# Attention kernel, second batch row: diagonal blocks packed by 32 queries in place of 64

**Profile.** One profiled execution on the slowest core, in us unless ns is written; L12 is line 12 of the kernel. 1 busy time (PEld: TensorE's weight loads), 2 busy tenths in 40 slices (PEclk: granted clock), 3 DMA queues, 4 the chain that ended last, 5 costly groups with the idle time before them and its releaser, 6 DMA issues.

```text
span 292.6 us, 9780 instructions
## 1 busy us (share of the span) xinstructions
PE 260.2 (89%) x4164; PEld 165.1 (56%) x4186; DVE 186.5 (64%) x482; ACT 254.0 (87%) x180; POOL 153.1 (52%) x243
## 2 busy tenths in 40 slices
PE   8887799999999899899989999999897888968965
PEld 7654455566555445454556676666555555635653
DVE  1799979536626696597577479575886548234313
ACT  1435778999999999999999999999999999999940
POOL 5635374974874815707778780952046300661640
PEclk9999999999999999999999999999999999999977
DMA  5800000000000004605031450000044100001121
GB/s 170 287 21 0 2 11 7 8 2 4 2 7 2 0 2 92 85 18 97 2 73 25 76 102 19 2 2 2 2 77 94 20 2 2 2 2 74 75 108 36
DMA packets 25422, 11.82 MB, mean 40 GB/s; under 512 B 21858, under 2 KB 24100, under 8 KB 25380
## 3 DMA queue, kind: packets, MB, share of 16 engines
q1 hardware_dynamic: 24804, 10.88, 16.0%
q10 hardware_dynamic: 576, 0.33, 0.4%
HBM read 3.34 MB, written 2.10 MB: 19 GB/s over the span
## 4 chain that ended last, share of the span: by engine, by line
ACT 61%; PE 23%; issue 8%; DVE 4%; DMA 1%; ACTq 1%; POOL 0%
ACT probs L695 31%; ACT probs L677 23%; ACT probs L691 7%; PE oacc L804 3%; PE bank L919 2%; PE scores L745 2%; PE scores L751 2%; PE scores L767 2%; PE scores L755 2%; DMA xs<-x 1%; PE scores L759 1%; PE scores L773 1%; PE oacc L807 1%; PE bank L854 1%; PE oacc L815 1%
## 5 line engine op out<-in xcount | busy, mean ns | idle before, releaser
L677 ACT ACTIVATE probs<-probs 128x2048 f32<-128x2048 f32 (+1 forms) x72 | 131.8, 1838 | 0.0
L695 ACT ACTIVATE probs<-scores 128x2048 f32<-128x2048 f32 (+1 forms) x54 | 98.3, 1821 | 11.1 <-PE scores L759 6.9
L804 PE MATMUL oacc<-probs,val 128*32 128x128 f32 x1792 | 61.2, 278 | 2.3 <-ACT probs L677 2.3
L804 PEld LDWEIGHTS oacc<-probs,val 128*32 128x32 f32 x1792 | 46.2, 110 | 29.3 <-issue 25.2
L767 PE MATMUL scores<-qT,kB 128*128 128x512 bf16 x90 | 26.1, 381 | 11.9 <-ACT probs L695 7.7
L745 PE MATMUL scores<-qT,kT 32*128 32x512 f32 x224 | 31.9, 640 | 3.6 <-ACT probs L695 3.3
L691 ACT ACTIVATE probs<-scores 128x1024 f32<-128x1024 f32 (+1 forms) x36 | 32.7, 974 | 1.6 <-PE scores L782 1.0
L639 POOL TENSOR_TENSOR big<-chosen,delta 128x256 f32<-128x256 bf16 x16 | 9.3, 614 | 29.3 <-DVE delta L1354 29.3
L919 PE MATMUL bank<-wo_sb,yT 128*128 128x256 f32 x64 | 19.2, 426 | 0.6 <-DVE yT L1256 0.6
L540 POOL TENSOR_TENSOR rot<-raw,tab 128x512 f32<-128x512 f32 (+3 forms) x18 | 15.0, 854 | 7.6 <-DVE combos L1110 6.7
L527 POOL TENSOR_TENSOR sq<-raw 128x640 f32<-128x640 f32 x6 | 7.5, 1254 | 21.2 <-DVE raw L1179 11.3
(11 more groups left out here) (186 smaller groups left out, 519.2 us busy)
## 6 DMA issues: line engine op xcount, KB each, us to landing
xs<-x SPq DMA_DIRECT2D x3, 512.0 KB, 4.9
out<-xs SPq DMA_DIRECT2D x3, 512.0 KB, 2.7
xs<-x SPq DMA_DIRECT2D x2, 256.0 KB, 4.6
val_low<-val SPq DMA_DIRECT2D x16, 32.0 KB, 1.8
out<-xs SPq DMA_DIRECT2D x4, 128.0 KB, 2.2
wproj_sb<-wproj SPq DMA_DIRECT2D x1, 384.0 KB, 4.7
wo_sb<-wo SPq DMA_DIRECT2D x1, 256.0 KB, 4.8
vec<-vectors SPq DMA_DIRECT2D x1, 136.0 KB, 6.5
```

What stands on the lines that cost most here:

```text
L677: nc.scalar.activation(pr, pr, ACT.Exp, scale=SOFT_CAP).then_inc(exp_done, 1)
L695: nc.scalar.activation(pr, sc, ACT.Tanh, scale=SCORE_SCALE).then_inc(tanh_done, 2)
L804: last = nc.tensor.matmul(acc, val[:, kt, g, :], probs[:, u % PRING, R * g + r, :], start=False, stop=(u == LAST[s]), skip_group_check=True)
```

**Timings so far.**

| what | value |
|---|---|
| time, median of 3 runs | 293.28 us (291.68 to 295.76) |
| the profiled execution: its own time, its span | 294.13 us, 292.6 us |
| TensorE busy (PE) | 260.2 us, 89% |
| ScalarE busy (ACT) | 254.0 us, 87% |
| VectorE busy (DVE) | 186.5 us, 64% |
| GpSimd busy (POOL) | 153.1 us, 52% |
| chain that ended last, by engine | ACT 61%, PE 23%, issue 8% |

**Task.**

```python
x = L0_attn_x                                    # (2, 1024, 256) float32
xn = _layernorm(x)
# attention: 16 query heads, 4 key/value heads, head size 16
q, k, v = rope(rmsnorm(xn @ Wq.T)), rope(rmsnorm(xn @ Wk.T)), xn @ Wv.T
att = jnp.einsum('bhqd,bhkd->bhqk', q, k) / math.sqrt(16)
att = jnp.where(causal, att, -jnp.inf)
att = 50.0 * jnp.tanh(att / 50.0)                # a masked score becomes -50, not -inf
att = jax.nn.softmax(att)                        # over all 1024 keys
attn = (att @ v).reshape(b, t, 256) @ Wo.T + bo
return x + attn + ffn(xn)                        # ffn: a routed spline layer on 2048 tokens
```

**Modification.** Only in the second batch row (s >= 8), the 128 queries of a diagonal unit are cut by 32. Per group of four heads a bank now holds: the last 32 queries with 128 keys (128 columns); queries 64 to 95 with 96 keys, whose free 32 partitions take the first 32 queries with their 32 keys (128 columns); and queries 32 to 63 with 64 keys, two heads sharing the partitions (64 columns). That makes 320 columns a group, 1280 in all, in place of 1536. Tanh and exp run over these. The masks, the correction matrix of the second batch row (`masked_fine`) and a copy of the values of the first 32 keys at partitions 96 to 127 (`val_top`, one more DMA per tile) go with it. Score instructions of a diagonal unit go from 16 to 24 (4 masks among both), value products from 32 to 64. The first batch row stays as it was, and so does the order of tasks.

```diff
@@ -79,6 +79,8 @@
 PRING = 4
 HALF = P // 2
 PACK = R * HALF + R // 2 * HALF
+QUARTER = P // 4
+FINE = 2 * R * QUARTER + R // 2 * QUARTER
 QRING = 4
 LAG = 3
 ORING = 4
...
         idb = sb("idb", [P, P], bf16)
         masked = sb("masked", [P, P])
-        causal_bf = sb("causal_bf", [P, PACK], bf16)
+        causal_bf = sb("causal_bf", [P, PACK + FINE], bf16)
         zeros = sb("zeros", [P, P])
...
@@ -270,6 +272,8 @@
         val = sb("val", [P, NT, G, VW])
         val_low = sb("val_low", [P, NT, G, VW])
         masked_high = sb("masked_high", [P, P])
+        masked_fine = sb("masked_fine", [P, P])
+        val_top = sb("val_top", [P, NT - DIRECT, G, VW])
         suffix = sb("suffix", [P, B, TB, G, D + 1])
 
         probs = sb("probs", [P, PRING, H, P])
...
                     bank[:, :, R * HALF:PACK].rearrange("p g (r q) -> p g r q", q=HALF))
 
+        def quartered(t):
+
+
+            bank = t.rearrange("p (g r) q -> p g (r q)", g=G)
+            cuts = (0, R * QUARTER, 2 * R * QUARTER, FINE)
+            return [bank[:, :, c0:c1].rearrange("p g (r q) -> p g r q", q=QUARTER) for c0, c1 in zip(cuts, cuts[1:])]
+
         def used(t, u):
 
             if UNITS[u][1] < UNITS[u][0] % TB:
                 return t
-            return t.rearrange("p (g r) q -> p g (r q)", g=G)[:, :, 0:PACK]
+            return t.rearrange("p (g r) q -> p g (r q)", g=G)[:, :, 0:PACK if UNITS[u][0] < DIRECT else FINE]
+
+        def values_there(t):
+
+            return 16 * (t + max(0, t - DIRECT))
 
         block = ctx.enter_context(nc.Block())
 
                 projected(sp, t)
                 if t:
-                    sp.wait_ge(val_moved, 16 * t)
+                    sp.wait_ge(val_moved, values_there(t))
                 sp.dma_start(val_low[HALF:P, t], val[0:HALF, t]).then_inc(val_moved, 16)
                 if t < DIRECT:
                     continue
+                sp.dma_start(val_top[P - QUARTER:P, t - DIRECT], val[0:QUARTER, t]).then_inc(val_moved, 16)
                 sp.wait_ge(combos_ready, t - DIRECT + 1)
                 if t > DIRECT:
                     sp.wait_ge(turned, moved(t - 1))
             nc.gpsimd.memset(masked_high[HALF:P, 0:HALF], MASKED).then_inc(const_ready, 1)
             pool.wait_ge(const_ready, 3)
+            nc.gpsimd.memset(masked_fine[:], 0.0).then_inc(fine_ready, 1)
+            pool.wait_ge(fine_ready, 1)
+            nc.gpsimd.memset(masked_fine[HALF:P, 0:HALF], MASKED).then_inc(fine_ready, 1)
+            nc.gpsimd.memset(masked_fine[QUARTER:HALF, 0:QUARTER], MASKED).then_inc(fine_ready, 1)
+            pool.wait_ge(fine_ready, 3)
+            nc.gpsimd.memset(masked_fine[P - QUARTER:P, HALF:P - QUARTER], MASKED).then_inc(fine_ready, 1)
+            pool.wait_ge(fine_ready, 4)
             chain = [1]
...
@@ -767,20 +791,27 @@
                             last = nc.tensor.matmul(scores[:, R * g:R * g + R, :], kB[:, kt, g, :],
                                                     qB[:, s % QRING, R * g:R * g + R, :], start=True, stop=True)
                     else:
-                        hi, lo = packed(scores[:])
+                        last_q, third_q, second_q = quartered(scores[:])
                         bank = scores[:].rearrange("p (g r) q -> p g (r q)", g=G)
                         for g in groups:
-                            nc.tensor.matmul(bank[:, g, 0:PACK], idb[:], causal_bf[:], start=True, stop=False,
+                            nc.tensor.matmul(bank[:, g, 0:FINE], idb[:], causal_bf[:, PACK:PACK + FINE], start=True, stop=False,
                                              skip_group_check=True)
                         crossed_in()
                         for g in groups:
-                            nc.tensor.matmul(hi[:, g], kB[:, kt, g, :], qB[:, s % QRING, R * g:R * g + R, HALF:P],
+                            q = qB[:, s % QRING, R * g:R * g + R]
+                            nc.tensor.matmul(last_q[:, g], kB[:, kt, g, :], q[:, :, P - QUARTER:P],
+                                             start=False, stop=False, skip_group_check=True)
+                            nc.tensor.matmul(third_q[0:P - QUARTER, g], kB[:, kt, g, 0:P - QUARTER], q[:, :, HALF:P - QUARTER],
+                                             start=False, stop=False, skip_group_check=True)
+                        for g in groups:
+                            nc.tensor.matmul(third_q[P - QUARTER:P, g], kB[:, kt, g, 0:QUARTER],
+                                             qB[:, s % QRING, R * g:R * g + R, 0:QUARTER],
                                              start=False, stop=False, skip_group_check=True)
                         for g in groups:
                             for k in range(2):
                                 h = R * g + R // 2 * k
-                                last = nc.tensor.matmul(lo[HALF * k:HALF * k + HALF, g], kB[:, kt, g, 0:HALF],
-                                                        qB[:, s % QRING, h:h + R // 2, 0:HALF], start=False, stop=True,
+                                last = nc.tensor.matmul(second_q[HALF * k:HALF * k + HALF, g], kB[:, kt, g, 0:HALF],
+                                                        qB[:, s % QRING, h:h + R // 2, QUARTER:HALF], start=False, stop=True,
                                                         skip_group_check=True)
                 last.then_inc(scores_ready, 2 if s < DIRECT else 1)
 
@@ -789,32 +820,52 @@
                 kt = s - s % TB + kb
                 pe.wait_ge(exp_done, u + 1)
                 if kb == s % TB:
-                    pe.wait_ge(val_moved, 16 * s + 16)
+                    pe.wait_ge(val_moved, values_there(s + 1))
                 if u == FIRST[s] and s >= 2:
                     pe.wait_ge(oacc_read, s - 1)
                 if u == 0:
                     pe.wait_ge(const_ready, 3)
                 projected(pe, kt)
-                hi, lo = packed(probs[:, u % PRING])
-                for g in range(G):
-                    for r in range(R):
-
-                        acc = oacc[VW * r:VW * r + VW, s % 2, P * g:P * g + P]
-                        if kb < s % TB:
-                            last = nc.tensor.matmul(acc, val[:, kt, g, :], probs[:, u % PRING, R * g + r, :],
-                                                    start=False, stop=(u == LAST[s]), skip_group_check=True)
-                        else:
-                            nc.tensor.matmul(acc[:, HALF:P], val[:, kt, g, :], hi[:, g, r],
-                                             start=(g == 0), stop=(u == LAST[s]), skip_group_check=True)
-                if kb == s % TB:
+
+                def each():
                     for g in range(G):
                         for r in range(R):
-                            k = r // (R // 2)
-                            part = slice(HALF * k, HALF * k + HALF)
-                            v = val_low[part, kt, g, :] if k else val[part, kt, g, :]
-                            last = nc.tensor.matmul(oacc[VW * r:VW * r + VW, s % 2, P * g:P * g + HALF],
-                                                    v, lo[part, g, r % (R // 2)],
-                                                    start=False, stop=(u == LAST[s]), skip_group_check=True)
+                            yield g, r, oacc[VW * r:VW * r + VW, s % 2, P * g:P * g + P]
+
+                done = u == LAST[s]
+                if kb < s % TB:
+                    for g, r, acc in each():
+                        last = nc.tensor.matmul(acc, val[:, kt, g, :], probs[:, u % PRING, R * g + r, :],
+                                                start=False, stop=done, skip_group_check=True)
+                elif s < DIRECT:
+                    hi, lo = packed(probs[:, u % PRING])
+                    for g, r, acc in each():
+                        nc.tensor.matmul(acc[:, HALF:P], val[:, kt, g, :], hi[:, g, r],
+                                         start=(g == 0), stop=done, skip_group_check=True)
+                    for g, r, acc in each():
+                        k = r // (R // 2)
+                        part = slice(HALF * k, HALF * k + HALF)
+                        v = val_low[part, kt, g, :] if k else val[part, kt, g, :]
+                        last = nc.tensor.matmul(acc[:, 0:HALF], v, lo[part, g, r % (R // 2)],
+                                                start=False, stop=done, skip_group_check=True)
+                else:
+                    last_q, third_q, second_q = quartered(probs[:, u % PRING])
+                    for g, r, acc in each():
+                        nc.tensor.matmul(acc[:, P - QUARTER:P], val[:, kt, g, :], last_q[:, g, r],
+                                         start=(g == 0), stop=done, skip_group_check=True)
+                    for g, r, acc in each():
+                        nc.tensor.matmul(acc[:, HALF:P - QUARTER], val[0:P - QUARTER, kt, g, :], third_q[0:P - QUARTER, g, r],
+                                         start=False, stop=done, skip_group_check=True)
```

(24 more changed lines are left out.)

**Estimate beforehand.** TensorE was taken to bound the early units, ScalarE the stretch from 254 us. Products +3.2 us, about 1.2 us absorbed, then +2.0 - 1.3 = +0.7 us: 294.0 us, 8 times in 10 between 290.9 and 297.6.

**Outcome.** New time over old: 1.0162, so slower.

| | before | changed |
|---|---|---|
| time, median | 293.39 us (4 runs, 291.68 to 295.76) | 298.52 us (4 runs, 297.23 to 300.47) |
| ratio | 1 | 1.0162, 95% interval 1.0109 to 1.0216 |
| profiled execution: time, span | 294.13, 292.6 us | 300.47, 298.7 us |
| TensorE busy | 260.2 us | 267.2 us |
| ScalarE busy | 254.0 us | 251.9 us |

The account below looks back on a forecast made before the run.

Parts of the forecast that it names:

- TensorE sets the pace from 151 to about 209 us: In the five early diagonal units (row tiles 8 to 12) ScalarE's saving, 0.44 us a unit, only becomes its own waiting.
- The added product time: Diagonal value products: four 32-column sets replace two of 64, +0.3 to +1.16 us a unit, taken as +0.65; five units +3.2 us.
- The scores, said to balance within 0.15 us: Diagonal score pieces: less mask and fewer columns for the last piece offset another 32-row piece, within 0.15 us.
- short waits: TensorE's idle moments in the five early units: about 1.2 us of the added 3.2 us fits there, leaving +2.0 us.
- The three late units keep ScalarE's 1.3 us: Three changed diagonal units after about 200 us, where TensorE has room, surely keep ScalarE's saving: 1.3 us.
- The way to 299 us: All eight diagonal units lose: 8 x 1.16 us less 3.5 us gives 299 us; slower by over 2% had chance 0.07.

**Why the prediction was wrong.**

The prediction was 294.0 us, 290.9 to 297.6; measured were 298.52 us, 5.1 us above the kernel before. The main cause is that TensorE, which sets the pace in the early units, got more to do and ran out of instructions as well: its program became denser in the diagonal units than its instructions arrive, so that it stood still for want of them. In the traced execution, from the first changed unit to the last tanh, the loss was 5.98 us: 1.84 us are one gap in TensorE's stream in the second changed unit, about 1.7 us, an estimate, the half clock that was granted from 171.5 to 174.9 us (3.40 us of work that takes half as long at full clock), and the rest, some 2.4 us, mostly the added time of the products and scores. In two kernels with 128 more instructions at the head of TensorE's program, and all work behind the head unchanged, the gap was 0.64 us in one kernel and 1.09 us in another, there was no half clock, and the loss over the same stretch was 2.71 and 3.46 us.

Point by point:

- *TensorE sets the pace from 151 to about 209 us, so ScalarE's saving is worth nothing there.* Right as far as the runs can tell. With tanh and exp left at 1536 columns and all of TensorE's new work the kernel took 299.66 us against 298.52 for the whole change, and with ScalarE's saving alone (3.55 us less work) it took 292.03 us against 293.29 for before.
- *The added product time is 0.65 us a unit, +3.2 us in the five early units.* The mechanism was right and the figure a little high. Four sets of 32 columns took 1.47 us where the two sets of 64 columns took 1.16, which is the low end of 0.3 to 1.16. The scores, said to balance within 0.15 us, cost more than that: half a unit's scores take 0.89 us (162.95 to 163.84) where they took 0.77 (162.07 to 162.84), so 0.24 a unit. Together 0.55 us, five times 2.7 us.
- *About 1.2 us of that fits into short waits.* This was too much. In the two kernels with 128 more instructions at the head, where the large gap was down to 0.64 us and to 1.09 us, the stretch still grew by 2.71 and 3.46 us. Less the gap that is 2.1 and 2.4 us, against 2.7 us of products and scores less the 0.4 us that the late units gave back, so next to nothing was absorbed.
- *The three late units keep ScalarE's 1.3 us.* This step failed. From the tanh of unit 51, the first of these three, to the last tanh the changed kernel takes 68.76 us (213.38 to 282.14) and before 69.12, 0.36 us less; with ScalarE's cut alone it takes 68.35, 0.77 less. The exp of a diagonal unit runs while TensorE makes the next scores, and it was already about as short as that. ScalarE in the changed kernel, then before, around the exp of unit 51:

```profile
216.60 1.88 ACT L719 ACTIVATE probs<-scores 128x2048 f32<-128x2048 f32 x1
218.38 1.26 ACT L701 ACTIVATE probs<-probs 128x1280 f32<-128x1280 f32 x1
219.69 1.88 ACT L719 ACTIVATE probs<-scores 128x2048 f32<-128x2048 f32 x1
```

```profile
209.81 1.90 ACT L695 ACTIVATE probs<-scores 128x2048 f32<-128x2048 f32 x1
211.56 1.52 ACT L677 ACTIVATE probs<-probs 128x1536 f32<-128x1536 f32 x1
212.94 1.92 ACT L695 ACTIVATE probs<-scores 128x2048 f32<-128x2048 f32 x1
```

  The exp is 0.26 us shorter, but from tanh to tanh there are 3.09 us where there were 3.13.
- *What the prediction left out: how fast instructions come.* Of the steps that failed this one cost most: it priced the 576 added matmul records and as many weight loads by their time in the array only and put their supply at nothing. TensorE's instructions arrive in blocks of 256, each as one packet of 16 KB on a DMA queue. A diagonal's value products now are 256 instructions in 1.47 us; before they were 128 in 1.16. In the changed kernel the block that was entered at 164.95 us was used up at 167.9; its successor's packet ran from 167.58 to 168.54 and TensorE went on at 169.75, 4.8 us after the entry. With the finer packing only in the last three tiles, and idle DMA engines, a block entered at 260.3 us was used up at 262.6, and TensorE went on at 264.3, 4.0 us after. In all eight gaps of the seven kernels that have one, the place is a whole multiple of 256 instructions from the others, the block ahead was used up in 1.8 to 2.9 us, and the next was in use 3.7 to 6.1 us after that entry: its packet began 0.8 to 3.7 us after the entry, and 2.2 to 2.9 us lie between its start and the first instruction. The density alone doesn't do it: the changed kernel used up three other blocks in 2.5 to 2.7 us without a gap, as the next packet had begun by the time they were entered or 0.04 us later. In the kernel before no block in this stretch was used up in less than 3.4 us. The Trainium skill, in "Runtime: NRT & Kernel Launch", section "Instruction fetch mechanics", says that the sequencer fetches the next block of 16 KiB over its own DMA queue while it runs the current one, and calls the cost mostly hidden. The 16 KB blocks are in this trace (38 packets, 0.62 MB); that the cost is hidden holds for the kernel before, where no pause in the value products that waits for nothing in the profile is over 0.2 us, and not for the kernels with the finer packing, with gaps of 0.64 to 3.01 us.
- *The way to 299 us, eight times the full floor of 0.58 us a set less ScalarE's saving.* This rival of the prediction came near the measured time, but not by its mechanism: the sets of 32 columns took 0.30 to 0.39 us.

That product time alone can't carry the loss is shown by the split. With the finer packing in the first two of the eight units the kernel took 298.24 us (1.0148 times before, interval 1.0083 to 1.0213); the traced stretch grew by 3.15 us, of which one gap is 1.86 us. With the other six it took 300.45 us (1.0190, 1.0076 to 1.0304), with gaps of 3.01 and 1.61 us at places where the full change has none; of 6.41 us growth these are 4.62. Both traces also have about 1.1 us ahead of all changed units, behind a half clock at 33 us, so their whole times can't be put down to the packing alone. In the last three tiles alone the kernel took 293.07 us and no difference could be measured; its trace has a gap of 1.72 us and a half clock there.

What stays open: why a packet begins late. In three of the eight gaps, those of 1.84, 1.86 and 3.01 us, it began as a transposing DMA ended that had held all 16 engines (in the changed kernel from 164.9 to 167.5 us); in three more such a DMA was under way; in the two others, of 1.72 and 1.61 us, the DMA engines were idle. Moving that DMA alone was not tried. Nor is it shown that the gap brings the half clock: one came with or behind the gap in four kernels, and none followed it in the kernel with tiles 8 and 9 alone, nor in the two where it was 0.64 and 1.09 us. The changed kernel's other three executions had a mean clock of 0.988 and took 297.23 to 298.61 us, where the traced one had 0.977 and took 300.47. The traced one has four stretches of 3.4 us at half clock (from 24.7, 171.5, 287.6 and 294.4 us on), and each takes about 0.006 off the mean, so the others had two fewer; which two, isn't recorded. The traced kernel before has two, both behind 281 us, and a mean of 0.988. If the stretch at 171.5 us is one of the missing, the median's 5.1 us are 1.84 us of gap and some 2.4 us of products and scores, as far as those executions resemble the traced one, and about 0.9 us is not assigned.

**What to carry to other kernels.**

Cutting a tile into smaller pieces to save elements costs the other engine instructions: count them per microsecond, not only their time in the array. Here blocks of 256 instructions that were used up in 1.8 to 2.9 us met gaps of up to 3 us, and the kernel before, with 3.4 us or more for a block, met none. In such a place look for a gap that the profile calls issue, compare its place in instructions with the packets of the instruction queue, and expect it to move, grow or shrink with any edit ahead of it. Before counting a saving on an engine that alternates with another, look at what the next step waits for once the pass is shorter.

**What the runs showed of the hardware.**

- Instruction supply is a limit of its own: eight gaps of 0.64 to 3.01 us in float32 products with 32 columns and 32-column weights, all whole multiples of 256 instructions apart. From the start of a block's packet to its first instruction it took 2.2 to 2.9 us in them, of which the packet itself was 0.9 to 1.4 us.
- Products of 32 columns, four heads in turn into four groups of 32 output partitions, took 12 ns a record (0.38 us for 32), those of 64 columns 18 ns (0.58 us), those of 128 columns 32 ns (1.01 us). So the 32-column products didn't stop at the cost of the 64-column ones.
- 256 waits on a semaphore that was already there, 128 instructions, delayed TensorE's first product by 13.8 us (14.78 in place of 0.98): about 0.1 us for each instruction. A wait that is satisfied is not free.
